# Attention steps on VectorE: the score maxima's wait narrowed to their own buffer pair, one reciprocal moved between the maxima

## The chip, the cores and the metric

The kernel runs on one core of one Trainium2 chip. The metric is the device time of one execution in microseconds, as the median of several runs. A core has TensorE (PE in the profile, its weight loads are PEld), VectorE (DVE), ScalarE (ACT), GpSimd (POOL) and SyncE (SP), each with its own in-order queue of instructions. They meet only at semaphores.

## The reference, cut to what matters

A "macaron" layer over 2048 tokens of width 128: half a mixture-of-experts step, attention, half a mixture-of-experts step. Only attention is touched. It works on 16 blocks of 128 tokens with 16 heads of width 64, and each block looks at itself and at the block before it through a band (a relative bias and a mask).

```python
logits = jnp.einsum('bhtd,bhpd->bhtp', Q, K) / math.sqrt(dq) + bias + extra
W = jax.nn.softmax(logits, axis=-1)
A = jnp.einsum('bhtp,bhpd->bhtd', W, V)
A = A.transpose(0, 2, 1, 3).reshape(b, t, h * dq)
return A @ Wproj + bproj
```

## The kernel before

Attention runs in four groups (g = 0 to 3) of 512 tokens, which is four blocks each. A group has 16 steps (NQ), and a step s handles four heads of one block; two further steps (LAG = 2) drain the pipeline. The four heads of a step are two pairs, an even pair 2s and an odd pair 2s+1. The order on each engine is written by hand, and this is the way of one step's heads through the engines:

- **PE, `scores`** (line 1483): eight matmuls write the four heads' scores, 128x256 each, into PSUM. The semaphore `s_full` is raised once, behind the last of the eight.
- **DVE, the maxima** (line 1147): four instructions, one a head, add the band to the scores, write the logits into one of the four buffers `lg_s[i]` and the row maximum into `nmx`. `l_ready` counts heads. The four buffers are reused in every step, so a maximum must wait until ScalarE has read the logits that its buffer held.
- **ACT, the exponential** (line 780): one instruction a head reads `lg_s[i]`, writes `ex_s` and the row sum. `p_ready` counts heads.
- **DVE, `recip`** (line 1122): the reciprocals of the two sums of a pair. `rc_ready` counts pairs.
- **POOL** (line 545): multiplies the pair's 128x512 exponentials by them and raises `pn_ready`.
- **PE, `pt`** (line 1492): four transposes of that pair, behind a wait for its `pn_ready`.
- **DVE, `pt_out`** (line 1118): copies the transposed pair from PSUM.
- **PE, `av`** (line 1502): eight matmuls with the values.

A pair whose scores come in step s is transposed and multiplied with the values in step s+2. On PE a step therefore reads, in this order: `pt` of the even pair of step s-2, `pt` of its odd pair, `e_mm` (one matmul for the band of step s+4; in some steps it stands behind the first `av`, in the last four it is missing), `scores` of step s, `av` twice, and in some steps more: the output projection (line 1513, after steps 7, 11 and 15), transposes of the next group's or of finished tokens (steps 4 and 8), routing (step 10). The queue is in order, so `scores` cannot start before both transposes.

DVE before the change reads, in step s:

```python
pt_out(g, 2 * (s - LAG))          # even pair of step s-2
recip(g, 2 * s - 1)               # odd pair of step s-1: waits for all exponentials of step s-1
pt_out(g, 2 * (s - LAG) + 1)      # odd pair of step s-2
...                               # four maxima of step s
recip(g, 2 * s)                   # even pair of step s: waits for its first two exponentials
```

Other work stands in DVE's queue at some steps: `x_lo` (step 5), statistics (steps 0 and 3), `z_add`, and the routing of tokens in steps 11 to 13 of the groups from 1 on. Their work ahead of and behind attention (expert tiles, projections to Q, K, V) is untouched.

Of the kernel before, what the change touches and what calls it, by code (L numbers as in the profile page):

```python
# [41 lines left out]
NQ = 4 * NBLK  # L42
NP = 2 * NQ
NH = 4 * NQ
# [105 lines left out]
def macaron(nc, x_in, wq, bq, wk, wv, wproj, bproj, wr, br, brev, wrt, wg, bg, wu, bu, wo, bo, out):  # L150
    with ExitStack() as ctx:
# [3 lines left out]
        def sem(name):  # L155
            return ctx.enter_context(nc.semaphore(name))
# [138 lines left out]
        def pool_count(name):  # L295
# [39 lines left out]
        s_full, l_ready, p_ready, rc_ready, pn_ready, pt_full, pt_done, av_full, av_done = (  # L335
            sem(n) for n in ("scores_full", "logits_ready", "exp_ready", "recip_ready", "normed_ready",
                             "pt_full", "pt_done", "av_full", "av_done"))
# [508 lines left out]
        def _(dve):  # L846
# [9 lines left out]
            def stats(name):  # L856
                n = NORM[name]
                k = int(name[1:]) % 4
                st, mv = norm_bufs(n)[0:2]
                if n >= 6:  # L860
                    dve.wait_ge(xn_ready, n - 1)
                    v.memset(gate[:, 2:3], 0.0)
                for t in range(NBLK):
                    ins = v.bn_stats(st[:, t, :], x[:, 4 * k + t, :])
                ins.then_inc(stats_done, 1)
                dve.wait_ge(stats_done, n + 1)
                v.memset(gate[:, 2:3], 0.0)
                for t in range(NBLK):
                    ins = v.bn_aggr(mv[:, t, :], st[:, t, :])
                ins.then_inc(mv_ready, 1)  # L870

            def x_lo(g):
                dve.wait_ge(xh_ready, g + 1)
                v.tensor_tensor(xl[:, :], misc[:, :], xh[:, :].bitcast(F32), ALU.subtract).then_inc(misc_done, 1)

            def route_a(j):
                f, b, nb = ROUNDS[j]
                lg_, dl_, _, _, _, _, _, mx_ = route_bufs(j)[0:8]
                if f == 0:
                    dve.wait_ge(routed, j + 1)  # L880
                    src = bank[6 + j][:, 0:nb * E]
                    v.tensor_copy(lg_, src.rearrange("p (t e) -> p t e", t=nb)).then_inc(rt_link, 1)
                else:
                    use = USE["r", j + 2]
                    dve.wait_ge(misc_full, use + 1)
                    v.tensor_copy(lg_, misc[:, 0:nb * E].rearrange("p (t e) -> p t e", t=nb)).then_inc(misc_done, 1)
                    dve.wait_ge(misc_done, use + 1)
                    v.memset(gate[:, 3:4], 0.0).then_inc(rt_link, 1)
                dve.wait_ge(rt_link, j * RT + 1)
                v.tensor_reduce(mx_, lg_, X, ALU.max).then_inc(rt_link, 1)  # L890
                dve.wait_ge(rt_link, j * RT + 2)
                v.tensor_tensor(dl_, lg_, mx_.unsqueeze(2).to_broadcast([P, nb, E]), ALU.subtract).then_inc(rt_link, 1)
# [159 lines left out]
            def z_add(g, b):  # L1052
                dve.wait_ge(misc_full, USE["z", g, b] + 1)
                o = x[:, 4 * g + b, :]
                v.tensor_tensor(o, misc[:, 0:P], o, ALU.add).then_inc(misc_done, 1)
                if b == 3:
                    dve.wait_ge(misc_done, USE["z", g, b] + 1)
                    v.memset(gate[:, 1:2], 0.0).then_inc(z_added, 1)

            def qk_out(g, i):  # L1060
                dve.wait_ge(qkv_full[1], g * (NQK // 2) + i // 4 * 2 + i % 2 + 1)
                src = bank[i % 4][:, :]
                if i < 8:
                    if i == 2 and g:
                        dve.wait_ge(k_carried, g)
                    v.tensor_copy(kt[:, i, P:], src).then_inc(qkv_done[1], 1)
                else:
                    v.tensor_scalar(qt[:, i - 8, :], src, 0.125, bias[:, BQ + i - 8:BQ + i - 7],  # L1068
                                    ALU.mult, ALU.add).then_inc(qkv_done[1], 1)
# [37 lines left out]
            def v_out(g, j):  # L1107
                dve.wait_ge(v_full[1], g * (NV // 2) + v_count(j))
                if j == 1 and g:
                    dve.wait_ge(v_carried, g)  # L1110
                c = 512 * (j % 2)
                v.tensor_copy(vt[:, 1 + j // 2, c:c + 512], v_bank[j % 3][:, :]).then_inc(v_done[1], 1)  # L1112

            def pt_out(g, p):
                if p >= 2:
                    dve.wait_ge(av_full, g * NP + p - 1)
                dve.wait_ge(pt_full, g * NP + p + 1)
                v.tensor_copy(pt_s[p % 2], ptb[p % 2][:, :]).then_inc(pt_done, 1)  # L1118

            def recip(g, p):  # L1120
                dve.wait_ge(p_ready, g * NH + 2 * p + 2)
                v.reciprocal(rsum[:, 2 * p:2 * p + 2], sums[:, 2 * p:2 * p + 2]).then_inc(rc_ready, 1)  # L1122

            def attention(g):
                for s in range(NQ + LAG):
                    if s >= LAG:
                        pt_out(g, 2 * (s - LAG))
                    if 1 <= s <= NQ:
                        recip(g, 2 * s - 1)
                    if s >= LAG:  # L1130
                        pt_out(g, 2 * (s - LAG) + 1)
                    if s == X_STEP + 1 and g + 1 < NGROUP:
                        x_lo(g + 1)
                    if s - 1 in Z_STEPS:
                        z_add(g, Z_STEPS.index(s - 1))
                    if s == BR_STEP + 1 and g >= 1:
                        route_a(1 + g)
                    if s < NQ:
                        dve.wait_ge(s_full, g * NQ + s + 1)
                        dve.wait_ge(wide_full[s % 4], 16 * (4 * g + s // 4 + 1))  # L1140
                        if s or g:
                            dve.wait_ge(p_ready, g * NH + 4 * s)
                        v.memset(gate[:, 0:1], 0.0)
                        for i in range(4):
                            n = 4 * s + i

                            v.tensor_tensor_reduce(out=lg_s[i],  # L1147
                                                   in0=bank[2 * (s % 2) + i % 2][:, 256 * (i // 2):256 * (i // 2) + 256],
                                                   in1=wide[:, s % 4, 256 * i:256 * i + 256],
                                                   scale=-1.0, scalar=3.0e38, op0=ALU.add, op1=ALU.min,  # L1150
                                                   accum_out=nmx[:, n:n + 1]).then_inc(l_ready, 1)
                        if s < 2:
                            v_out(g, (1, 5)[s])
                        recip(g, 2 * s)
                        if s < 2:
                            v_out(g, (2, 6)[s])
                        if s == 0 and g + 1 < NGROUP:
                            dve.wait_ge(comb, 4 * g + 8)
                            stats(f"t{g + 1}")
                        if s == 3 and g >= 1:  # L1160
                            dve.wait_ge(z_added, g)
                            stats(f"x{3 + g}")
                        if g >= 1 and BR_STEP < s < BR_STEP + 4:
                            first = (4, 7, 10, RT + 1)
                            route_b(1 + g, range(first[s - BR_STEP - 1], first[s - BR_STEP]))
                    if s == NQ + 1 and g + 1 < NGROUP:
                        qk_out(g + 1, 2)
                        qk_out(g + 1, 3)
                    if s == PX_STEP + 1 and g >= 2:
                        place(g)  # L1170
# [53 lines left out]
            for g in range(NGROUP):  # L1224
                attention(g)
                if g + 1 < NGROUP:
                    qkv(g + 1)
# [400 lines left out]
```

## Time and profile before

| | |
|---|---|
| median of 3 runs | 669.04 us (666.35 to 669.32) |
| the profiled execution's own time | 669.64 us |
| its span, first to last instruction | 667.9 us |
| outside the span | 1.7 us |
| busy share PE / DVE / ACT / POOL | 86% / 68% / 55% / 45% |
| mean granted TensorE clock | 0.967 of full speed |

The span is what the rows below are timed in. A busy share is an average over stages with different limits; the stage of interest here is attention, from the first to the last maxima of each of the four groups. Rows of a timeline give the start from the span's beginning, the duration, the engine, the line, and in brackets the idle time before the instruction with what ended it.

### The profile page before, as it was taken

To read this page: it belongs to the slowest core of one execution; us is meant where nothing else is said; L and a number is where in the kernel's file an instruction comes from. 1 tells how busy PE (TensorE), PEld (TensorE's weight loads), DVE (VectorE), ACT (ScalarE), POOL (GpSimd) and SP (SyncE) were. 2 spreads that over 40 slices of the span, in tenths; PEclk is the share of its full clock that TensorE was granted. 3 is DMA by queue.
4 is the path that set the end of the run, shared out by engine and by line. 5 is a ranking of instruction groups with operands and counts; after the bars stand their busy time and mean duration, and the time that the engine had idled before them with its cause. 6 is when DMAs were issued, how large, how long until landed. Compare 5 with 4: busy or idle time off the path is not lost.

```text
span 667.9 us, 13440 instructions
## 1 busy us (share of the span) xinstructions
PE 571.6 (86%) x4111; PEld 455.4 (68%) x4111; DVE 450.9 (68%) x1592; ACT 365.4 (55%) x1023; POOL 300.1 (45%) x345
## 2 busy tenths in 40 slices
PE   3539799988999998999889999978999869999980
PEld 2528688875677775667666677755677658888870
DVE  6876455745887746868747868573868856866762
ACT  5515375543877545776545775424775527555540
POOL 5655436004365552554442545344654441226514
PEclk9999899998999999999999999979999979999995
DMA  8653254215677217666026666006766211233432
GB/s 274 197 176 108 80 165 124 69 54 166 189 213 207 67 30 206 192 185 179 2 63 187 193 175 174 1 28 189 222 170 183 64 44 53 73 95 104 113 98 67
DMA packets 112549, 86.43 MB, mean 129 GB/s; under 512 B 8624, under 2 KB 109024, under 8 KB 112480
## 3 DMA queue, kind: packets, MB, share of 16 engines
q1 hardware_dynamic: 108384, 77.18, 40.5%
q0 software_dynamic: 4096, 8.40, 4.4%
q8 instruction: 35, 0.57, 0.4%
q14 instruction: 34, 0.28, 0.2%
HBM read 50.95 MB, written 34.60 MB: 128 GB/s over the span
## 4 chain that ended last, share of the span: by engine, by line
PE 52%; DVE 17%; issue 10%; ACT 9%; POOL 7%; DMA 4%; POOLq 0%; DVEq 0%; ACTq 0%; SPq 0%
PE bank L1502 6%; ACT work L780 5%; PE bank L1492 5%; PE bank L1513 4%; POOL xs L495 3%; DVE work L1118 3%; PE bank L1483 3%; PE bank L1260 3%; PE bank L1352 3%; PE bank L1354 2%; PE bank L1353 2%; PE bank L1349 2%; PE bank L1368 2%; PE bank L1262 2%; PE bank L1261 2%
## 5 line engine op out<-in xcount | busy, mean ns | idle before, releaser
L545 POOL TENSOR_TENSOR work<-work,rsum 128x512 f32<-128x512 f32 x128 | 132.2, 1043 | 157.4 <-DVE rsum L1122 148.8
L780 ACT ACTIVATE work<-work,nmx 128x256 f32<-128x256 f32 x256 | 127.2, 498 | 75.2 <-DVE nmx L1147 50.0
L1118 DVE COPY work<-bank 128x512 f32<-128x512 f32 x128 | 86.8, 683 | 35.5 <-PE bank L1492 35.4
L1147 DVE CUSTOM_DVE_ANT_0 work<-bank,wide 128x256 f32<-128x256 f32 x256 | 93.0, 419 | 4.0 <-issue 3.8
L1502 PE MATMUL bank<-work,vt 128*64 128x128 f32 x1024 | 77.4, 282 | 10.7 <-DVE work L1118 10.2
L1502 PEld LDWEIGHTS bank<-work,vt 128*64 128x64 f32 x1024 | 54.0, 136 | 41.9 <-issue 22.3
L1483 PE MATMUL bank<-kt,qt 64*128 64x256 f32 x512 | 72.6, 402 | 3.7 <-DVE qt L1068 3.7
L1492 PE MATMUL bank<-ident,work 128*128 128x128 f32 x512 | 69.7, 278 | 1.3 <-DVE vt L1112 1.2
L677 ACT ACTIVATE work<-bank 128x256 f32<-128x256 f32 x99 | 38.0, 384 | 58.3 <-PE bank L1354 58.1
L1492 PEld LDWEIGHTS bank<-ident,work 128*128 128x128 f32 x512 | 56.1, 141 | 10.3 <-issue 4.1
L1010 DVE TENSOR_TENSOR work<-bank,work 128x256 f32<-128x256 f32 x99 | 41.7, 421 | 30.4 <-ACT work L677 27.1
L495 POOL DMA_INDIRECT xs<-xn,idx x32 | 31.0, 969 | 61.8 <-DVE cumin L979 36.4
L1483 PEld LDWEIGHTS bank<-kt,qt 64*128 64x128 f32 x512 | 44.3, 186 | 21.0 <-issue 18.3
L711 ACT ACTIVATE es<-bank 128x512 f32<-128x512 f32 x60 | 35.2, 587 | 32.8 <-PE bank L1411 23.9
L526 POOL DMA_INDIRECT work<-ys,idx x32 | 30.6, 958 | 48.0 <-issue 36.5
L1349 PE MATMUL bank<-b_all,oh 128*128 128x512 f32 x99 | 44.5, 450 | 6.2 <-DVE b_all L1204 5.8
L526 POOL DMA_INDIRECT wide<-ys,idx x32 | 30.3, 946 | 41.0 <-DMA ys<-work 17.8
L780 ACT ACTIVATION_READ_ACCUMULATOR work<-work,nmx 128x1 f32 x256 | 48.1, 188 | 0.0
L1352 PE MATMUL bank<-w_all,xth 128*128 x99 | 40.6, 410 | 6.7 <-DVE xtl L1002 6.7
L495 POOL DMA_INDIRECT xs<-wide,idx x32 | 32.7, 1021 | 19.1 <-issue 18.0
L1023 DVE TENSOR_TENSOR work<-bank,work 128x256 f32<-128x256 f32 (+1 forms) x52 | 21.3, 410 | 29.0 <-ACT work L691 28.9
L691 ACT ACTIVATE work<-bank 128x256 f32<-128x256 f32 (+1 forms) x52 | 19.5, 374 | 39.1 <-PE bank L1390 36.8
(216 smaller groups left out, 1338.9 us busy)
## 6 DMA issues: line engine op xcount, KB each, us to landing
wide<-skew SPq DMA_DIRECT2D x64, 512.0 KB, 5.0
skew<-es SPq DMA_DIRECT2D x64, 256.0 KB, 4.1
es<-xs SPq DMA_DIRECT2D x47, 128.0 KB, 2.6
ys<-work SPq DMA_DIRECT2D x47, 128.0 KB, 1.8
skew<-kt SPq DMA_DIRECT2D x4, 512.0 KB, 3.1
xs<-work SPq DMA_DIRECT2D x1, 1984.0 KB, 13.8
xs<-work SPq DMA_DIRECT2D x2, 960.0 KB, 7.0
x<-in_L_attn_X SPq DMA_DIRECT2D x4, 256.0 KB, 3.8
```

Source lines behind the costliest of these rows:

```text
L495: nc.gpsimd.indirect_dma_start(out=xs[buf], out_offset=bass.IndirectOffsetOnAxis(ap=idx[:, k, b:b + 1], axis=0), in_=src, in_offset=None). ...
L526: nc.gpsimd.indirect_dma_start(out=dst, out_offset=None, in_=ys[buf], in_offset=bass.IndirectOffsetOnAxis(ap=idx[:, k, b:b + 1], axis=0)). ...
L545: nc.gpsimd.tensor_tensor(pn_s[p % 4].rearrange("p (h c) -> p h c", h=2), ex_s[p % 4].rearrange("p (h c) -> p h c", h=2), ri, ALU.mult).th ...
L780: nc.scalar.activation(ex_s[n // 2 % 4][:, 256 * (i % 2):256 * (i % 2) + 256], lg_s[i], ACT.Exp, bias=nmx[:, n:n + 1], scale=-1.0, accum_o ...
L1010: v.tensor_tensor(hd_s[n % 4], bank[n % 3][:, M:2 * M], sg_s[n % 3], ALU.mult).then_inc(hd_ready, 1)
L1118: v.tensor_copy(pt_s[p % 2], ptb[p % 2][:, :]).then_inc(pt_done, 1)
L1147: v.tensor_tensor_reduce(out=lg_s[i], in0=bank[2 * (s % 2) + i % 2][:, 256 * (i // 2):256 * (i // 2) + 256], in1=wide[:, s % 4, 256 * i:25 ...
L1349: mm(o, oh[:, n:n + 1].to_broadcast([P, P]), b_all[:, 0:512], start=True, stop=False)
L1352: mm(o, hi, weights(n, 0, 512), start=False, stop=False)
L1483: ins = mm(bank[2 * (s % 2) + hh][:, 256 * jj:256 * jj + 256], qt[r, j, P * b:P * b + P], kt[r, j, P * b:P * b + 2 * P], start=True, stop= ...
L1492: ins = nc.tensor.transpose(ptb[p % 2][:, P * k:P * k + P], pn_s[p % 4][:, P * k:P * k + P], ident[:, :])
L1502: ins = mm(acc[64 * hh:64 * hh + 64, P * (p % 4):P * (p % 4) + P], vt[:, b + k, P * j + 64 * hh:P * j + 64 * hh + 64], pt_s[p % 2][:, 256 ...
```

## The change

The wait ahead of a step's maxima now asks, from step 1 on, for two heads fewer: the first two exponentials of the step before, whose buffers the first two maxima write. The reciprocal of the odd pair of step s-1, whose own wait asks for all exponentials of that step, leaves its place between the two copies `pt_out` and goes between the second and the third maximum of step s, so that its wait also covers the buffers of the third and fourth. Behind the last step (s == NQ) it comes after both copies. Nothing is computed otherwise, and no other engine's queue changes.

```diff
--- before.py
+++ after.py
@@ -1125,10 +1125,10 @@
                 for s in range(NQ + LAG):
                     if s >= LAG:
                         pt_out(g, 2 * (s - LAG))
-                    if 1 <= s <= NQ:
-                        recip(g, 2 * s - 1)
                     if s >= LAG:
                         pt_out(g, 2 * (s - LAG) + 1)
+                    if s == NQ:
+                        recip(g, 2 * s - 1)
                     if s == X_STEP + 1 and g + 1 < NGROUP:
                         x_lo(g + 1)
                     if s - 1 in Z_STEPS:
@@ -1139,10 +1139,12 @@
                         dve.wait_ge(s_full, g * NQ + s + 1)
                         dve.wait_ge(wide_full[s % 4], 16 * (4 * g + s // 4 + 1))
                         if s or g:
-                            dve.wait_ge(p_ready, g * NH + 4 * s)
+                            dve.wait_ge(p_ready, g * NH + 4 * s - (2 if s else 0))
                         v.memset(gate[:, 0:1], 0.0)
                         for i in range(4):
                             n = 4 * s + i
+                            if i == 2 and s:
+                                recip(g, 2 * s - 1)
 
                             v.tensor_tensor_reduce(out=lg_s[i],
                                                    in0=bank[2 * (s % 2) + i % 2][:, 256 * (i // 2):256 * (i // 2) + 256],
```

## Rows read from the trace of the kernel before

**Rows 1.** Busy time by engine in group 0's steps: stretch, us busy (instructions), clock, DMA

```profile
171.00:236.00 65.00, 64.31 (x577) 48.85 (x576) 50.63 (x225) 47.27 (x158) 36.33 (x38) 1.00 0.56 157
```

**Rows 2.** DVE timeline, group 0, steps 9 and 10: start, us, instruction, idle before

```profile
209.30 0.17 DVE L1122 RECIPROCAL rsum<-sums 128x2 f32<-128x2 f32 x1 [0.19 <-ACT work L780]
...
210.29 0.17 DVE L1122 RECIPROCAL rsum<-sums 128x2 f32<-128x2 f32 x1 [0.21 <-ACT work L780]
...
211.00 0.42 DVE L1147 CUSTOM_DVE_ANT_0 work<-bank,wide 128x256 f32<-128x256 f32 x1
...
211.69 0.42 DVE L1147 CUSTOM_DVE_ANT_0 work<-bank,wide 128x256 f32<-128x256 f32 x1
```

**Rows 3.** PE timeline, group 0, steps 10 and 11

```profile
210.88 1.09 PE L1502 MATMUL bank<-work,vt 128*64 128x128 f32 x16
...
211.90 1.09 PE L1492 MATMUL bank<-ident,work 128*128 128x128 f32 x8
...
213.16 1.13 PE L1483 MATMUL bank<-kt,qt 64*128 64x256 f32 x8
```

**Rows 4.** POOL timeline, the two multiplications that step 11 transposes

```profile
209.61 2.04 POOL L545 TENSOR_TENSOR work<-work,rsum 128x512 f32<-128x512 f32 x2 [1.36 <-DVE rsum L1122]
```

**Rows 5.** Timeline of all engines, group 0, step 2

```profile
179.61 1.13 PE L1483 MATMUL bank<-kt,qt 64*128 64x256 f32 x8
...
180.80 0.42 DVE L1147 CUSTOM_DVE_ANT_0 work<-bank,wide 128x256 f32<-128x256 f32 x1 [0.63 <-issue]
```

**Rows 6.** Timeline of all engines, group 1, step 13 into step 14

```profile
317.54 0.66 DVE L1118 COPY work<-bank 128x512 f32<-128x512 f32 x1
...
318.25 0.42 PEld L1502 LDWEIGHTS bank<-work,vt 128*64 128x64 f32 x8 [0.24 <-DVE work L1118]
...
318.84 1.09 PE L1492 MATMUL bank<-ident,work 128*128 128x128 f32 x8
...
319.87 1.13 PE L1483 MATMUL bank<-kt,qt 64*128 64x256 f32 x8
```

**Rows 7.** DVE timeline: marker of line 1143, once a step, just behind the first maximum's start

```profile
180.82 0.06 DVE L1143 MEMSET gate<- 128x1 f32 x1
...
198.63 0.06 DVE L1143 MEMSET gate<- 128x1 f32 x1
...
203.77 0.06 DVE L1143 MEMSET gate<- 128x1 f32 x1
...
214.38 0.06 DVE L1143 MEMSET gate<- 128x1 f32 x1
...
219.57 0.06 DVE L1143 MEMSET gate<- 128x1 f32 x1
...
229.55 0.06 DVE L1143 MEMSET gate<- 128x1 f32 x1
...
270.29 0.06 DVE L1143 MEMSET gate<- 128x1 f32 x1
...
290.04 0.06 DVE L1143 MEMSET gate<- 128x1 f32 x1
...
299.45 0.06 DVE L1143 MEMSET gate<- 128x1 f32 x1
...
303.39 0.06 DVE L1143 MEMSET gate<- 128x1 f32 x1
...
322.83 0.06 DVE L1143 MEMSET gate<- 128x1 f32 x1
...
474.32 0.06 DVE L1143 MEMSET gate<- 128x1 f32 x1
...
493.00 0.06 DVE L1143 MEMSET gate<- 128x1 f32 x1
```

**Rows 8.** Busy time by engine in two stretches with PE waiting; columns as in rows 1

```profile
315.00:328.00 13.00, 10.95 (x106) 8.06 (x105) 11.74 (x51) 7.46 (x29) 6.27 (x6) 1.00 0.11 36
...
442.00:446.00 4.00, 1.44 (x3) 1.16 (x4) 2.94 (x9) 0.00 (x0) 2.90 (x4) 0.57 0.14 49
```

## Prediction, put on record before the changed kernel was run

> **What bounds the kernel now.** I read the busy table by stretches first. In group 0's attention PE is busy for 64.31 of 65 us at full clock, while DVE has 50.63, ACT 47.27 and POOL 36.33 [rows 1]. So nothing that DVE does sooner can help there; only something that stops PE can change the time. The reader is to see that the stage has next to no idle PE time to win back, and that the page's long waits (POOL for the reciprocals, ACT for the maxima) are waits of engines with time to spare.
>
> Then I read the timeline of one plain step. DVE waits 0.19 us ahead of the even pair's reciprocal, 0.21 us ahead of the odd pair's, and starts the first maximum of step 10 at 211.00 [rows 2]. POOL multiplies the two pairs one right behind the other from 209.61, 2.04 us for both, and ends at 211.65 [rows 4]. PE begins their transposes at 211.90 and the next scores at 213.16 [rows 3]. Eight transposes without the band matmul take 1.03 us (318.84 to 319.87) [rows 6], so four take 0.51, and the odd pair's turn comes at 212.41. Its data had been there since 211.65: the odd pair has 0.76 us to spare. This is the figure that the change touches. The marker that DVE sets once a step gives the pace: 3.33 to 3.56 us a step over the plain runs of group 0 (the five steps from 180.82 to 198.63 take 17.81, the three from 203.77 to 214.38 take 10.61, the three from 219.57 to 229.55 take 9.98) [rows 7].
>
> **The change, part by part.**
>
> *The narrower wait.* The first two maxima now need only the first two exponentials of the step before. The even pair's reciprocal, earlier in the same queue, has waited for the same two, so this wait never holds. With the odd reciprocal gone from between the copies, DVE loses a wait of 0.21 us and the instruction itself, at most 0.17 us [rows 2]. What hides the gain: the maxima also need the step's scores. In step 2 DVE sat idle for 0.63 us and then started 1.19 us after the scores had (179.61 to 180.80) [rows 5], and scores come at the pace of a full PE. Value in the PE-bound steps: nothing. In the steps in which DVE is the slow one (routing, steps 10 to 14 of groups 1 to 3: 303.39 to 322.83 is 4.86 us a step [rows 7]) the instruction's place is worth between 0 and 0.17 us; over four steps in three groups that is at most 2.0 us of gain.
>
> *The moved reciprocal.* Before, it started 0.71 us ahead of the first maximum (210.29 against 211.00). Now it takes the place of the third maximum, 0.69 us behind the first (211.00 to 211.69) [rows 2]. It is 1.40 us later, against 0.76 us to spare. No DMA is issued by it and none moves. Who waits: POOL's multiplication of the odd pair, and behind that PE's transposes of the odd pair. Behind those stand, in PE's in-order queue, the band matmul, the scores of that step and both value products. And the scores are what the next maxima wait for, behind which the next odd reciprocal now stands. So the change closes a loop that runs once a step. Its terms, from the start of the first maximum:
>
> - two maxima, then the reciprocal: 0.69 us [rows 2]
> - start of the reciprocal to start of POOL: 0.31 us (209.30 to 209.61) [rows 2, 4]
> - one multiplication: 1.02 us, half of 2.04 [rows 4]
> - end of POOL to PE: 0.05 us. No row shows PE really held by POOL, so I take the handover from DVE to PE: a copy ends at 317.54 + 0.66 = 318.20 and the load starts at 318.25 [rows 6]
> - four transposes: 0.51 us, and 0.08 us for a PE that starts from a stop: eight value matmuls that had waited took 0.59 us (318.25 to 318.84) [rows 6], against 0.51 for eight of the sixteen that ran without a stop (210.88 to 211.90) [rows 3]
> - the band matmul: 0.23 us (1.26 from transposes to scores with it [rows 3], 1.03 without [rows 6])
> - start of the scores to the first maximum: 1.19 us [rows 5]
>
> The sum is 0.69 + 0.31 + 1.02 + 0.05 + 0.59 + 0.23 + 1.19 = 4.08 us with the band matmul and 3.85 without. DVE reaches the maxima in time, since its two copies fit between. In the step with `x_lo` the band matmul comes behind the scores but this copy stands ahead of the maxima; I price it like its neighbours.
>
> The Trainium skill (TensorE: Matmul & The Clock Gate, Part 2, Step-by-step) says that PE pulls weight loads ahead of matmuls in flight. By that rule a restart could cost nothing and the loop would be 4.00 us, the total 2.6 us lower than below; the row with 0.59 speaks for a cost, and I keep it.
>
> Where the loop binds, the new pace is the loop's. I take the runs from rows 7:
>
> - group 0: 5 steps 17.81 to 20.40, 3 steps 10.61 to 12.24, and 3 steps without band matmul 9.98 to 11.55: +2.59 + 1.63 + 1.57 = 5.79 us
> - groups 1 and 2: 5 steps 19.75 (270.29 to 290.04) to 20.40, 1 step 3.94 (299.45 to 303.39) to 4.08, 1 step from 3.33 to 3.85 (the last, behind the marker at 322.83, taken at the pace of group 0's last three, 9.98 / 3): +0.65 + 0.14 + 0.52 = 1.31 us each, 2.62 for both
> - group 3, without the next group's turns: 5 steps 18.68 (474.32 to 493.00) to 20.40, the two others as in group 1: +1.72 + 0.14 + 0.52 = 2.38 us
>
> The later groups lose less because several of their steps already last longer than the loop; there the odd pair's lateness falls into time in which DVE or ACT held the step anyway. The steps that I leave out are longer than 4.08 us: those with the projection (198.63 to 203.77 is 5.14, 214.38 to 219.57 is 5.19 [rows 7]) put PE work between the scores and the next transposes, and that work covers the lateness. If it were not there, these would pay 0.7 us each as well. The first two steps of a group carry the value projections and are covered likewise. Against the small gain in DVE-bound steps I set that PE there has run ahead of DVE, and starts the projection later by as much as that lead is lost; I book the two at zero together, within 1.5 us either way.
>
> Sum: 5.79 + 2.62 + 2.38 = 10.8 us on the profiled execution's 669.64, which is 680.4. That execution lies 0.6 us above the median of the runs, 669.04, so against the median it is 679.8. I predict 680.
>
> Bounds of the loop over its 32 steps (11 + 3 x 7): without the restart's 0.08 it is 2.6 us less, +8.2. With 0.14 us from POOL to PE, as DVE to POOL takes (209.30 + 0.17 = 209.47 to 209.61 [rows 2, 4]), in place of 0.05 it is 2.9 us more, +13.7. With the 1.5 us of the small terms the forecast's own range is 676 to 684.5.
>
> **The rivals.**
>
> *The odd pair is in time after all, and the kernel is no slower.* It needs the path from reciprocal to transposes (0.31 + 1.02 + 0.05 = 1.38 us) to be shorter by the 0.64 us by which the move overruns the spare time (1.40 - 0.76). What would be left is DVE's gain: at most 2.0 us in the routing steps, and at most the lost wait of 0.21 us in the steps without the band matmul, three in group 0 and one in each other group, where PE is not quite full. That is 2.0 + 6 x 0.21 = 3.3 us: 665.8, at the edge of half a per cent. For it speaks only that POOL's spans are roughly recorded; against it that 2.04 us for two stands in every such row of this stage. Chance 5%.
>
> *The loop binds, but in part.* If PE's recorded places are later than its real ones, or the maxima can follow the scores more closely than 1.19, each step loses 0.3 us less: 10.8 - 32 x 0.3 = 1.2 us, 670.2 at the far end, 673 in the middle. Chance 12%.
>
> *The lateness spreads.* The steps that I call covered (four projection or turning steps a group, and the group's start) each pay up to 0.7 us in addition, since maxima, exponentials and the release of buffers are all later: 16 x 0.5 = 8 us, 688. What speaks for it: ACT's exponentials of a step now always start behind late scores. Against it: ACT has 47 us of work in 65. Chance 9%.
>
> *The clock falls.* PE will now stop in most steps. Where it stood for much of a stretch, busy 1.44 us of 4, the granted clock was 0.57, near the lower (1.2 GHz) of its two levels; where it was busy 10.95 of 13 us, with stops, it stayed at 1.00 [rows 8]. The new steps have PE busy for some 3.3 of 4.08 us, near the second row. If the clock fell to 1.2 GHz all the same, a step of 3.35 us of PE work would last up to 6.7: 32 x (6.7 - 4.1) = 83 us more, 763. Chance 2%. The Trainium skill (TensorE: Matmul & The Clock Gate, Part 1) says that the clock is gated by how busy PE has lately been; by that rule alone more idle time in every step speaks for this rival, and the second of the two rows against it. A smaller effect of the kind is likelier: the stretch at 442 sits between two groups, and whether the clock falls there may change with the timing, by a few us at most.
>
> **How the numbers follow.** The forecast, 676 to 684.5, has 72%. The partial loop 12%, the spreading 9%, no loop 5%, the clock 2%. For a range that holds 8 in 10 I take the forecast's and part of the cases beside it: 674 to 686.5. Half a per cent, 3.3 us, is about what a measurement of this kernel tells from no change. Slower by more: the forecast, the spreading, the clock and about half of the partial case, 88%. Within: 10%. Faster by more: 2%, since only DVE's whole gain at once would reach it.
>
> **What would show it.** In the changed kernel's trace: (1) the marker pace in the plain runs of group 0 at 4.0 to 4.2 us, 3.8 to 3.9 in its last three steps, and projection steps nearly as before; (2) the odd reciprocal without any wait, and POOL's two multiplications no longer back to back; (3) a new wait of PE, 0.7 us a step, at the transposes for POOL (line 1492 for line 545), some 8 us in group 0 against none now; (4) DVE idle ahead of the first maximum, for the scores; (5) group 0 longer by about 6 us and groups 1 to 3 by 1.3 to 2.4 each. I would be wrong if the pace stays at 3.35, which means that the odd pair's path is shorter than the rows say, or if the loss shows in projection steps too.

## The result, and the profile after: slower by 1.9%

The changed kernel takes 680.38 us (median of 10 runs, 677.71 to 685.13) against 668.04 us (665.15 to 670.67) for the kernel before in the same session. The ratio is 1.0192 with a 95% interval of 1.016 to 1.0224. The profiled execution has a span of 678.8 us against 667.9 before, 10.9 us more.

The marker that DVE sets once a step shows where the time went. This is DVE's timeline of the changed kernel, at the ends of runs of plain steps in groups 0, 1 and 3:

```profile
181.96 0.06 DVE L1143 MEMSET gate<- 128x1 f32 x1
...
202.34 0.06 DVE L1143 MEMSET gate<- 128x1 f32 x1
...
207.51 0.06 DVE L1143 MEMSET gate<- 128x1 f32 x1
...
219.79 0.06 DVE L1143 MEMSET gate<- 128x1 f32 x1
...
224.95 0.06 DVE L1143 MEMSET gate<- 128x1 f32 x1
...
236.54 0.06 DVE L1143 MEMSET gate<- 128x1 f32 x1
...
277.38 0.06 DVE L1143 MEMSET gate<- 128x1 f32 x1
...
297.81 0.06 DVE L1143 MEMSET gate<- 128x1 f32 x1
...
481.93 0.06 DVE L1143 MEMSET gate<- 128x1 f32 x1
...
502.39 0.06 DVE L1143 MEMSET gate<- 128x1 f32 x1
```

Set against [rows 7]: the five steps of group 0 went from 17.81 to 20.38 us, its next three from 10.61 to 12.28, its last three from 9.98 to 11.59; five steps of group 1 from 19.75 to 20.43, of group 3 from 18.68 to 20.46. The reader is to see that the steps of these runs are now nearly all alike, about 4.09 us with the band matmul and 3.86 without, whatever they were before. Time that is the same in steps with different work points to a loop and not to an amount of work; the experiments below test it.

From the first to the last marker of a group it is 63.99, 66.88, 67.02 and 67.74 us, and was 58.18, 65.40, 65.63 and 65.45: +5.81, +1.48, +1.39 and +2.29, in all 10.97 us. That is the whole difference of the two spans. What lies outside the groups differs by at most 1.5 us a stretch, in both directions, and comes to nothing in all.

The page's first two lines of the changed kernel for PE against POOL (line 1494 is `pt`, 1492 before), then the stretch of group 0 (columns as in [rows 1]):

```profile
L1494 PE MATMUL bank<-ident,work 128*128 128x128 f32 x512 | 77.8, 282 | 18.0 <-POOL work L545 16.6
L1494 PEld LDWEIGHTS bank<-ident,work 128*128 128x128 f32 x512 | 55.4, 141 | 35.8 <-POOL work L545 25.6
```

```profile
172.00:237.00 65.00, 60.22 (x526) 43.91 (x526) 48.54 (x214) 44.60 (x147) 33.22 (x35) 1.00 0.58 163
```

PE now waits 16.6 us for POOL's multiplication, in 32 places, which is about 0.52 us each. Before, the matmuls had no such wait. In group 0 it is idle for 4.8 us of 65, where it was 0.7 [rows 1], and the clock stayed at 1.00.

One turn of the loop in the changed kernel's timeline, all engines, group 0, from the maxima of step 9 to those of step 10:

```profile
211.58 0.42 DVE L1149 CUSTOM_DVE_ANT_0 work<-bank,wide 128x256 f32<-128x256 f32 x1 [0.55 <-issue]
...
212.26 0.16 DVE L1122 RECIPROCAL rsum<-sums 128x2 f32<-128x2 f32 x1
...
212.57 2.04 POOL L545 TENSOR_TENSOR work<-work,rsum 128x512 f32<-128x512 f32 x2 [1.56 <-DVE rsum L1122]
...
213.66 0.66 PE L1494 MATMUL bank<-ident,work 128*128 128x128 f32 x4 [0.53 <-POOL work L545]
...
214.48 1.14 PE L1485 MATMUL bank<-kt,qt 64*128 64x256 f32 x8
...
215.67 0.42 DVE L1149 CUSTOM_DVE_ANT_0 work<-bank,wide 128x256 f32<-128x256 f32 x1 [0.55 <-issue]
```

First maximum to reciprocal 0.68 us, to POOL 0.31, to PE 1.09, to the scores 0.82, to the next first maximum 1.19: 4.09. POOL's row counts two multiplications; the first ends at about 213.6, and PE starts behind it. The profile names no releaser for DVE's wait ("issue"), but the first maximum starts 1.19 us behind the scores in nearly every plain step, as in [rows 5] (in the steps with `x_lo` up to 1.53).

### The profile page after: what moved, and what is told of

It reads as the page before. It is cut to its first block, busy times and chain, and to the rows that moved or that the text cites. A ratio compares the mean times of both kernels' runs of the same rounds, so it can differ in the third digit from the quotient of the medians.

```text
span 678.8 us, 13440 instructions
## 1 busy us (share of the span) xinstructions
PE 576.0 (85%) x4111; PEld 455.4 (67%) x4111; DVE 452.1 (67%) x1592; ACT 366.7 (54%) x1023; POOL 300.9 (44%) x345
## 4 chain that ended last, share of the span: by engine, by line
PE 50%; DVE 20%; issue 12%; POOL 10%; ACT 4%; DMA 4%; POOLq 0%; DVEq 0%; ACTq 0%; SPq 0%
PE bank L1494 5%; DVE work L1118 4%; PE bank L1515 4%; PE bank L1504 4%; POOL work L545 3%; POOL xs L495 3%; PE bank L1485 3%; PE bank L1354 3%; PE bank L1262 3%; DVE work L1149 3%; PE bank L1356 2%; PE bank L1355 2%; PE bank L1264 2%; PE bank L1351 2%; PE bank L1370 2%
## 5 line engine op out<-in xcount | busy, mean ns | idle before, releaser
L1118 DVE COPY work<-bank 128x512 f32<-128x512 f32 x128 | 84.4, 686 | 43.9 <-PE bank L1494 43.7
L1149 DVE CUSTOM_DVE_ANT_0 work<-bank,wide 128x256 f32<-128x256 f32 x256 | 96.5, 416 | 17.5 <-issue 17.5
L1494 PE MATMUL bank<-ident,work 128*128 128x128 f32 x512 | 77.8, 282 | 18.0 <-POOL work L545 16.6
L1504 PE MATMUL bank<-work,vt 128*64 128x128 f32 x1024 | 75.2, 281 | 2.5 <-DVE work L1118 2.2
L495 POOL DMA_INDIRECT xs<-wide,idx x32 | 33.2, 1037 | 18.4 <-issue 16.6
```

The source lines that it names most:

```text
L495: nc.gpsimd.indirect_dma_start(out=xs[buf], out_offset=bass.IndirectOffsetOnAxis(ap=idx[:, k, b:b + 1], axis=0), in_=src, in_offset=None). ...
L1149: v.tensor_tensor_reduce(out=lg_s[i], in0=bank[2 * (s % 2) + i % 2][:, 256 * (i // 2):256 * (i // 2) + 256], in1=wide[:, s % 4, 256 * i:25 ...
L1494: ins = nc.tensor.transpose(ptb[p % 2][:, P * k:P * k + P], pn_s[p % 4][:, P * k:P * k + P], ident[:, :])
L1504: ins = mm(acc[64 * hh:64 * hh + 64, P * (p % 4):P * (p % 4) + P], vt[:, b + k, P * j + 64 * hh:P * j + 64 * hh + 64], pt_s[p % 2][:, 256 ...
```

## The experiments

Four theories were on trial. Theory 1, the prediction's: the reciprocal behind two maxima closes a loop over POOL, the transposes, the scores and the maxima. Theory 2: any delay of the odd reciprocal costs in proportion. Theory 3: the narrower wait, or a reciprocal between maxima, costs wherever it stands. Theory 4: the bound is DVE's or ACT's new order, and PE follows.

**The narrower wait alone**

```diff
-                            dve.wait_ge(p_ready, g * NH + 4 * s)
+                            dve.wait_ge(p_ready, g * NH + 4 * s - (2 if s else 0))
```

(on the kernel before, the reciprocal stays between the copies)

> The kernel before with only the narrower wait ahead of the maxima; the odd pair's reciprocal stays between the copies. Its own wait asks for all exponentials of the step before, so the narrower one can let nothing through earlier: every step as before (3.35 us in the plain ones), ratio 0.998 to 1.002. If the wait had a part of its own in the loss, the ratio would be over 1.003.

Measured: 1.0002 (0.9974 to 1.0029). In its trace the plain steps last 3.35 us. That half of the change does nothing by itself; the loss comes with the reciprocal's place.

**The reciprocal behind both copies, ahead of the maxima**

```diff
-                    if 1 <= s <= NQ:
-                        recip(g, 2 * s - 1)
                     if s >= LAG:
                         pt_out(g, 2 * (s - LAG) + 1)
+                    if 1 <= s <= NQ:
+                        recip(g, 2 * s - 1)
```

(on the kernel before)

> The odd pair's reciprocal goes behind both copies but ahead of the first maximum; the wait ahead of the maxima is that of the kernel before. Theory 1 (a loop once a step: the reciprocal behind two maxima, POOL, PE's transposes, the scores, the maxima): the reciprocal no longer stands behind the scores, so the loop is open. It is 0.63 us later than before, inside the 0.76 us that the odd pair had to spare. Pace of the plain steps 3.35 us, PE without waits for POOL, ratio to before 0.993 to 1.001. Theory 2 (any later place of the odd reciprocal costs, in proportion to how much later it is): 0.63 of the change's 1.40 us, so 0.45 of its loss, about 3.6 to 3.7 us a plain step, ratio about 1.009.

Measured: 0.9987 (0.997 to 1.0004). Plain steps 3.35 us, the last three of group 0 3.09, 3.11 and 3.26. The matmuls have no wait for POOL. The reciprocal is less late than the 0.63 us expected, as the timeline of group 0 shows ahead of the maxima of step 10:

```profile
210.10 0.15 DVE L1122 RECIPROCAL rsum<-sums 128x2 f32<-128x2 f32 x1
...
210.51 0.42 DVE L1147 CUSTOM_DVE_ANT_0 work<-bank,wide 128x256 f32<-128x256 f32 x1 [0.26 <-issue]
```

It starts 0.41 us ahead of the first maximum, where it was 0.71 us ahead in the kernel before: 0.30 us later, because the second copy no longer waits for it and moves up. By theory 2 that is 0.30 of 1.40 us, so 3.51 us a plain step and a ratio of about 1.004. Both are ruled out, so theory 2 falls and this much lateness is free, but the run does not test a delay close to the 0.76 us of spare time in the plain steps. The gain in the last steps fits the wait of 0.21 us [rows 2] that DVE no longer has between the copies.

**The reciprocal behind the first maximum, and behind the third**

```diff
-                            if i == 2 and s:
+                            if i == 1 and s:
                                 recip(g, 2 * s - 1)
```

```diff
                             if i == 2 and s:
+                                dve.wait_ge(p_ready, g * NH + 4 * s - 1)
+                            if i == 3 and s:
                                 recip(g, 2 * s - 1)
```

(both on the changed kernel)

> As the changed kernel, but the reciprocal stands behind the first maximum, not the second. Theory 1: the loop is one maximum (0.34 us) shorter, 4.09 becomes 3.75 us with the band matmul and 3.86 becomes 3.52 without. Only steps that were shorter than that lose: group 0's five steps about 18.9 us, its next three 11.4, its last three 10.6; groups 1 and 2 nearly as before. About 4 us in all, ratio 1.004 to 1.009. Theory 3 (what costs is a reciprocal between the maxima or the narrower wait, wherever it stands): as the changed kernel, ratio 1.019.

> As the changed kernel, but the reciprocal stands behind the third maximum, ahead of which a wait for three exponentials of the step before is put. Theory 1: the loop is 0.34 us longer, 4.43 us with the band matmul and 4.20 without, in 32 steps and in some that last 4.1 to 4.4 us now. Group 0's runs 22.2, 13.3 and 12.6 us; in all about 22 us over before, ratio 1.030 to 1.035. Theory 3: as the changed kernel, 1.019.

Measured: 1.0042 (1.0019 to 1.0065) behind the first, 1.0354 (1.033 to 1.0378) behind the third. Two neighbouring steps of each in group 0, behind the first maximum:

```profile
185.39 0.06 DVE L1143 MEMSET gate<- 128x1 f32 x1
...
189.14 0.06 DVE L1143 MEMSET gate<- 128x1 f32 x1
```

and behind the third:

```profile
182.98 0.06 DVE L1143 MEMSET gate<- 128x1 f32 x1
...
187.42 0.06 DVE L1143 MEMSET gate<- 128x1 f32 x1
```

With the reciprocal behind none, one, two or three maxima the plain step is 3.35, 3.75, 4.09 and 4.44 us. Between one and three it rises by a maximum's 0.34 to 0.35 a place; between none and one it does not rise by a maximum but from PE's full step to the loop's 3.75. The runs of group 0 came at 18.86, 11.44 and 10.57 us behind the first and 22.11, 13.32 and 12.62 behind the third, within 0.1 of the expectation. In total the first place adds 1.9 us to the groups' steps where about 4 were expected, since some steps of groups 1 to 3 got shorter (4.47 to 4.13 us; see the count, below). The third place is a little above the 1.030 to 1.035 expected, because the routing steps 12 to 14, which I had left out, grew too (to 4.71 and 4.96 us). Theory 3 falls: the place, not its being between maxima, sets the loss.

**PE's scores between the two pairs' transposes**

```diff
-                        pt(g, p0 + 1)
+                        if s >= NQ:
+                            pt(g, p0 + 1)
                     if s + 4 < NQ and not late(g, s):
                         e_mm(g, s + 4)
                     if s < NQ:
                         scores(g, s)
+                        if s >= LAG:
+                            pt(g, p0 + 1)
```

> DVE as in the changed kernel; on PE the scores of a step are put between the transposes of the even pair and of the odd pair, the same instructions otherwise. Theory 1: the scores no longer wait for the odd pair. What is left of the loop goes over the odd pair's copy on DVE: 0.69 + 0.31 + 1.02 + 0.05 + 0.77 + 0.63 = 3.47 us a plain step in place of 4.09, (4.07 with the copy x_lo in it), so the loss nearly goes: group 0's runs about 17.9, 10.8 and 10.4 us, ratio to before 1.000 to 1.005, with PE's waits for POOL much shorter. Theory 4 (DVE or ACT have themselves become the bound through the new order, PE only follows): the pace stays at 4.1, ratio 1.019.

Measured, on the changed kernel: 1.0426 (1.0387 to 1.0465). Both theories' numbers missed. The matmuls' waits for POOL are gone, as theory 1 has it, but the pace is 3.98 us, not 3.47. The timeline of this kernel, group 0, from the scores to the second value product:

```profile
216.70 1.13 PE L1485 MATMUL bank<-kt,qt 64*128 64x256 f32 x8
...
217.76 0.66 PE L1494 MATMUL bank<-ident,work 128*128 128x128 f32 x4
...
218.53 0.69 DVE L1118 COPY work<-bank 128x512 f32<-128x512 f32 x1 [0.94 <-PE bank L1494]
...
219.27 0.66 PE L1504 MATMUL bank<-work,vt 128*64 128x128 f32 x8 [0.27 <-DVE work L1118]
```

The odd pair's copy now lies bare between its transposes and its value product. In the old order the scores, 1.06 us of PE work, would cover it. If so, I had broken one loop and made another, and the run's time alone could not confirm theory 1. So the same edit went onto the kernel before:

> The kernel before with only PE's order changed as in the run with scores between: scores of a step between the transposes of the even and the odd pair. That run came out at 1.0426 with plain steps of 3.98 us and no wait of PE for POOL, where 3.47 had been expected. Explanation A: PE's new order makes a loop of its own (odd transposes, copy on DVE, second value product, next even transposes, band matmul, scores, odd transposes: 0.77 + 0.69 + 0.05 + 0.59 + 0.41 + 0.41 + 1.06 = 3.98), since the scores used to cover the copy. Then it is the same without the change: plain steps 3.98, ratio 1.035 to 1.045. Explanation B: the change's late reciprocal still holds the steps over some other way: then without the change the plain steps are 3.35 to 3.5 and the ratio is below 1.01.

Measured: 1.0479 (1.0444 to 1.0514), plain steps 3.98 and 3.99 us. Explanation A holds: the new loop is the experiment's own, it is there without the change, and at 3.98 us it is longer than the 3.47 us that theory 1 leaves of the change's. The ratio is above the range expected for it (1.035 to 1.045), as several routing and projection steps grew as well.

**POOL's multiplication made shorter**

```diff
-                    ri = rsum[:, 2 * p:2 * p + 2].unsqueeze(2).to_broadcast([P, 2, 256])
+                    w = 128 if p % 2 and (g or p >= 4) else 256
+                    ri = rsum[:, 2 * p:2 * p + 2].unsqueeze(2).to_broadcast([P, 2, w])
```

(and the operands cut to `[:, :, 0:w]`; the other half of the columns of the odd pairs stays unscaled, so the kernel's output is not the reference's. It stands here for its time alone.)

> The changed kernel, but POOL multiplies only the first 128 of each head's 256 columns in odd pairs (all but the first two of group 0), so part of the softmax is left unscaled; every wait and every other instruction stays. Theory 1 (the loop goes through POOL's multiplication of the odd pair): the loop gets shorter by what this multiplication gets shorter, some 0.4 to 0.5 us; plain steps about 3.6 us with the band matmul and 3.4 without, ratio 1.001 to 1.006. Theory 4 (DVE's or ACT's order is the bound, POOL only beside it): 4.09 as in the changed kernel, ratio 1.019.

> The control: the kernel before with the same shorter multiplication of odd pairs (the same part of the softmax unscaled). Theory 1: there POOL is on no loop, PE is full in the plain steps; pace 3.35, ratio 0.996 to 1.001. If POOL's speed matters in itself, it falls as far as in the changed kernel, by 1.5 per cent.

Measured: on the changed kernel 1.0047 (1.002 to 1.0073), on the kernel before 1.0008 (0.9988 to 1.0029). The odd pair's multiplication and two markers in the former (lines are shifted by one):

```profile
209.95 0.61 POOL L546 TENSOR_TENSOR work<-work,rsum 128x256 f32<-128x256 f32 x1 [1.40 <-DVE rsum L1123]
```

```profile
184.97 0.06 DVE L1144 MEMSET gate<- 128x1 f32 x1
...
188.64 0.06 DVE L1144 MEMSET gate<- 128x1 f32 x1
```

The instruction fell from 1.04 to 0.61 us, by 0.43, and the step from 4.09 to 3.67, by 0.42. The same cut on the kernel before moves no step (3.35 still). This is the cleanest of the tests: one term of the loop was changed and all orders and waits were kept, and the cut is paid back one for one where the loop is closed and not at all where it is open. Theory 4 falls, since neither DVE's nor ACT's order was touched.

**A version that beats both kernels**

With the reciprocal behind both copies, step 11 of groups 1 to 3 had become slower, 5.06 us against 4.49. Its timeline, DVE and POOL:

```profile
306.02 1.04 POOL L545 TENSOR_TENSOR work<-work,rsum 128x512 f32<-128x512 f32 x1 [1.06 <-DVE rsum L1122]
...
306.34 0.76 DVE L892 TENSOR_TENSOR dl<-lg,mx 128x32 f32<-128x32 f32 x1
```

Line 892, a subtraction on 32 elements a partition, lasts 0.76 us and ends 0.04 behind POOL's instruction. So in that step alone the reciprocal goes back between the copies (on the kernel with the reciprocal behind both):

```diff
+                    old = g >= 1 and s == BR_STEP + 1
+                    if old:
+                        recip(g, 2 * s - 1)
                     if s >= LAG:
                         pt_out(g, 2 * (s - LAG) + 1)
-                    if 1 <= s <= NQ:
+                    if 1 <= s <= NQ and not old:
                         recip(g, 2 * s - 1)
```

> As the run with the reciprocal behind both copies (0.9987), but in step 11 of groups 1 to 3 it stays between the copies. In that run this step had got 0.57 us slower (4.49 to 5.06), because line 892, a DVE instruction with two inputs in SBUF, lasted 0.76 us in place of 0.19 and ended 0.04 us behind POOL's multiplication, which had come to lie beside it. If that is the cause, line 892 is back at 0.19 us, the step at about 4.5, and the kernel 1.5 to 2 us faster: ratio 0.994 to 0.999. If not, it stays at 0.9987 with the step at 5.06.

Measured: 0.9982 (0.9955 to 1.0009), and in the trace

```profile
309.61 0.19 DVE L892 TENSOR_TENSOR dl<-lg,mx 128x32 f32<-128x32 f32 x1
```

with the step at 4.50 us. Line 892 and its step came back as expected, but the total left it open whether the kernel is faster than the one before, so it ran once more:

> The same kernel as in the run before (reciprocal behind both copies, but for step 11 of groups 1 to 3), once more, to tell 0.9982 (0.9955 to 1.0009) from no change. By its trace the four groups' steps take 252.1 us against 254.7 before, so 0.996 if nothing else moves; the rest of the kernel took between 409 and 417 us in the traces so far, and that may cover it: 0.994 to 1.000.

Measured: 0.9959 (0.9936 to 0.9982). The four groups' steps take 252.0 us in this trace against 254.7 before. The first run's interval includes 1 and the second's does not. Taken together they put it 0.2 to 0.4 per cent ahead of the kernel before, small but in the direction and of the size that the steps show in both traces (2.6 and 2.7 of 668 us is 0.4%), and by the ratios (1.0192 over 0.9982 and over 0.9959) faster than the changed kernel by 2.1 to 2.3 per cent.

## Why the prediction came out as it did, by its own steps

**What bounds the kernel.** Right. The part of the change that was to free DVE is worth nothing alone (1.0002), because PE was full and the wait never held.

**The overrun.** Right: 1.40 us later against 0.76 to spare. The run with the reciprocal behind both copies is the other side of it: there it is 0.30 us later, well inside the spare time, and PE lost nothing. My count for that run, 0.63 us, took the copies to stay where they were.

**The loop.** Its sum was 4.08 and 3.85 us; the trace has 4.09 and 3.86. The terms: two maxima and the reciprocal 0.69 (measured 0.68), to POOL 0.31 (0.31), POOL and handover 1.07 (1.09), odd transposes with restart and band matmul 0.82 (0.82), scores to maximum 1.19 (1.19). The size of the fourth term is right, but in part by luck, for the rows do not bear its working. The 0.08 us for a restart came from value matmuls, eight behind a wait (0.59 us) against half of sixteen (0.51). Eight that had not waited take as long, and the odd pair's four transposes can be timed alone, first in an unbroken run before, then behind POOL's in the changed kernel:

```profile
282.30 0.66 PE L1502 MATMUL bank<-work,vt 128*64 128x128 f32 x8
282.88 1.10 PE L1492 MATMUL bank<-ident,work 128*128 128x128 f32 x8
```

```profile
212.40 0.60 PE L1492 MATMUL bank<-ident,work 128*128 128x128 f32 x4
212.75 0.48 PE L1411 MATMUL bank<-b_mix,rs 128*128 128x512 f32 x1
```

```profile
213.66 0.66 PE L1494 MATMUL bank<-ident,work 128*128 128x128 f32 x4 [0.53 <-POOL work L545]
214.08 0.47 PE L1413 MATMUL bank<-b_mix,rs 128*128 128x512 f32 x1
```

The eight take 0.58 us without a wait, so halving sixteen was what made the 0.08. The four transposes take 0.35 us without a stop and 0.42 behind one, so a stop costs them 0.05 to 0.07 us. To the scores, in steps without the band matmul, it is 0.53 us without a stop (319.34 to 319.87) and 0.58 behind one (227.02 to 227.60), where the prediction had half of 1.03 and 0.08, 0.59. The Trainium skill (TensorE: Matmul & The Clock Gate, Part 2, Step-by-step) says that weight loads are pulled ahead of matmuls in flight. The restart that costs nothing, which the prediction drew from it, fits the value matmuls (0.59 against 0.58 us) and not the transposes.

**The count.** The runs of rows 7 were forecast at +10.8 us in all and the groups came at +10.97. Per group: 5.79 forecast and 5.81 measured in group 0, 1.31 against 1.48 and 1.39 in groups 1 and 2, 2.38 against 2.29 in group 3. Behind the last three figures stands some luck. The five steps of group 1 lasted 3.35, 4.20, 3.93, 3.80 and 4.47 us and last 4.03, 4.14, 4.07, 4.09 and 4.10. The prediction replaced their sum by five loops, and so let the two steps that were already longer than 4.08 us shrink to it, with no reason given. By its own rule, that only the shorter ones pay, the five steps lose 1.16 us in group 1 and not 0.65, and with the like in groups 2 and 3 the sum is some 12.2 us and not 10.8. What makes up for it is a gain of DVE that it did not see. In step 7 of group 1, before and then in the changed kernel:

```profile
287.80 1.14 PE L1483 MATMUL bank<-kt,qt 64*128 64x256 f32 x8
...
288.34 0.17 DVE L1122 RECIPROCAL rsum<-sums 128x2 f32<-128x2 f32 x1 [1.33 <-ACT work L780]
...
290.02 0.42 DVE L1147 CUSTOM_DVE_ANT_0 work<-bank,wide 128x256 f32<-128x256 f32 x1
```

```profile
296.59 1.13 PE L1485 MATMUL bank<-kt,qt 64*128 64x256 f32 x8
...
297.78 0.42 DVE L1149 CUSTOM_DVE_ANT_0 work<-bank,wide 128x256 f32<-128x256 f32 x1 [0.22 <-issue]
```

Before, ACT's exponentials came late in this step, and both copies and the odd reciprocal stood behind them, so the maxima started 2.22 us behind the scores. With the reciprocal moved they start 1.19 us behind, and the step went from 4.47 to 4.10 us. With the narrower wait alone it stays at 4.47, and with the reciprocal behind both copies and the old wait it is 4.37. So the change as a whole was worth 0.37 us here to DVE, in a step for which the prediction gave it nothing; no run splits it between its two parts.

**The small terms.** The routing steps were given a gain of 0 to 0.17 us each. From step 10 to step 14 of group 1 the four steps took 19.44 us and take 19.42, so the gain is next to nothing. It is not the same in all: the steps from 12 to 14 went from 4.25 and 4.68 to 4.37 and 4.62 us. In the one that lost 0.12 the odd pair's multiplication, later than before, lies beside line 911, a DVE instruction with two SBUF inputs: 0.59 us in place of 0.41, and POOL's two take 2.22 us in place of 2.04. The term set against it, a projection that starts later, has the right sign: the first projection step of groups 1 to 3 went from 5.01 to about 5.16 us. Both together are within the 1.5 us allowed.

**What would show it.** Of the five signs three came exactly (the pace, DVE's idle time ahead of the maxima, the groups' growth). Of sign 2, the reciprocal does run without a wait, but POOL's multiplications are still back to back in the plain step (212.57, 2.04 us for two); they are only paired otherwise, the odd one of a step with the even one of the next. Of sign 3, PE's wait is at the place named but 0.53 us, not 0.7, and group 0's idle time grew by 4.1 us, not 8: I had named a whole step's growth (0.74 us) as wait, while PE's modelled ends take up part of it.

**The total.** 680 forecast, 680.38 measured in its session, in which the kernel before was 668.04 and not 669.04; the difference was forecast at 10.8 us and is 12.3 by the medians, 10.9 by the spans. The ratio's interval, 1.016 to 1.0224, is 10.7 to 15.0 us and takes in all three. **The rivals**: the odd pair is not in time, the loop is not partial, the first projection steps grew by at most 0.16 us (5.14 to 5.17 and 5.01 to 5.17), and the clock stayed at 1.00 in the steps. In the prediction's partial loop, half of the 0.3 us a step would be 675 us and not the 673 given as its middle. PE is also busier in the new steps than the 3.3 of 4.08 us assumed for the clock's rival: 18.60 us of 20.38 in the five from 181.96 to 202.34, by its modelled ends. The Trainium skill (TensorE: Matmul & The Clock Gate, Part 1) says that the clock goes by how busy PE has been; with 60.22 us busy of 65 this trace shows no fall.

## What to carry to other kernels

When an instruction moves down an in-order queue, ask what the new instructions ahead of it wait for, and follow that wait round: if the moved instruction's own result feeds it, a loop is closed, and its sum is the new least time of a step. Compare the delay with the consumer's spare time first; behind the copies the same reciprocal was free, behind the third maximum it cost 3.5 per cent. Price the steps one by one and not by the sum of a run, since a run's mean hides steps that something else holds. To prove a loop, shorten one term of it in both kernels: in this kernel it was paid back one for one where the loop binds and not at all where it doesn't.

## What the runs showed of the hardware

A DVE instruction with two SBUF inputs can be held until a POOL multiplication that runs beside it has ended: line 892 took 0.76 us in place of 0.19 and ended 0.04 us behind POOL, in three of three such steps (0.76, 0.77, 0.77), and was back at 0.19 once POOL's instruction lay otherwise. The maxima, which read one input from PSUM and one from SBUF, run beside POOL at 0.42 us all the same. The Trainium skill (SBUF — State Buffer, Who interferes with whom) says that DVE and GpSimd share one pair of ports and that it is an exclusive lock; line 892 behaves so. Line 911 was stretched by only 0.18 us, and POOL's two multiplications by as much. In group 1 of the changed kernel:

```profile
323.63 0.59 DVE L911 TENSOR_TENSOR ge<-ge 128x256 f32<-128x256 f32 x1
...
323.89 1.22 POOL L545 TENSOR_TENSOR work<-work,rsum 128x512 f32<-128x512 f32 x1
```

It started while the first multiplication ran (322.89 to 323.93), and the second (here alone) started while line 911 ran. That fits two waits in turn, each for what was left of the other's instruction; it is read from one trace and not tested.
